# Smaller GpSimd pieces, one softmax for twelve token tiles, and one-hot comparisons inside a down projection

## The diff under test

GpSimd's subtraction of each of the 16 weight pieces (1,360 columns) is issued as eight instructions of 170 columns. The first layer's softmax is done in two parts, tiles 0 to 3 and 4 to 15: the largest and second choice for all twelve come at the end of pair 0, and their shares in pair 1. The first down projection moves from behind shared step 11 to behind step 7; VectorE makes the 32 lane comparisons in it, eight ahead of each of its four accumulations, in place of sixteen behind step 6 and sixteen behind step 7. The three tile comparisons go one each behind steps 8, 9 and 10, in place of all behind 8; the inverse and the slot tokens move from step 10 to 12, the table of experts from 9 to 14.

```diff
@@ -59,6 +59,7 @@
     FLAT = NEXP * WE
     NP = NT
     PIECE = FLAT // NP
+    SHARES = 8
     K_TOP = 2
     TILES = (N * K_TOP + E * (P - 1)) // P
     PAD = E // 2
@@ -69,7 +70,7 @@
     ST = SF // P + 1
     SR = [P] * (ST - 1) + [REST]
     EARLY = 3 * ST
-    DOWN = {2 * ST - 1: 0, EARLY - 1: 1, EARLY + 1: 2}
+    DOWN = {ST + 1: 0, EARLY - 1: 1, EARLY + 1: 2}
     WARM = 14
     SCALED = {EARLY + 1: (0, 1), EARLY + 3: (2,), B * ST - 1: (3,)}
     ROW = 2 * D
@@ -282,7 +284,7 @@
         s_put = [sem(f"s_put{c}") for c in range(2)]
         s_yg = [sem(f"s_yg{c}") for c in range(B)]
         SMALL = 16 * 5
-        PARTS = [slice(0, TPB), slice(TPB, 2 * TPB), slice(2 * TPB, NT)]
+        PARTS = [slice(0, TPB), slice(TPB, NT)]
         ALL = slice(0, NT)
         block = ctx.enter_context(nc.Block())
 
@@ -434,8 +436,11 @@
 
             for i in range(NP):
                 pool.wait_ge(sm["s_pcsc"], i + 1)
-                nc.gpsimd.tensor_tensor(w1s[:, LO, i * PIECE:(i + 1) * PIECE], piece[:, i % 2],
-                                        w1s[:, HI, i * PIECE:(i + 1) * PIECE], ALU.subtract).then_inc(sm["s_pclo"], 1)
+                for n in range(SHARES):
+                    part = slice(n * PIECE // SHARES, (n + 1) * PIECE // SHARES)
+                    at = slice(i * PIECE + part.start, i * PIECE + part.stop)
+                    ins = nc.gpsimd.tensor_tensor(w1s[:, LO, at], piece[:, i % 2, part], w1s[:, HI, at], ALU.subtract)
+                ins.then_inc(sm["s_pclo"], 1)
 
             pool.wait_ge(sm["s_tok"], 16 * B)
             pool.wait_ge(sm["s_rowid"], 1)
@@ -530,8 +535,8 @@
                 nc.scalar.activation(flat(wls[:, b, HI]), wl[:, b % 2], ACT.Copy).then_inc(sm["s_wlhi"], 1)
 
             for m in range(TWO):
-                if m == 1 or m == 2:
-                    exps(m, PARTS[m], 1.0 / (SH0 * SW))
+                if m == 1:
+                    exps(1, PARTS[1], 1.0 / (SH0 * SW))
                 if m >= 3 and m % 2 == 1:
                     h_hi(1, (m - 3) // 2)
                 split_piece(2 * m)
@@ -546,8 +551,7 @@
                     add_bias(1)
                 if m == 1:
                     act.wait_ge(s_x1[1], 16)
-                if m == 1 or m == 3:
-                    act.wait_ge(sm["s_r0"], 2 + m // 2)
+                    act.wait_ge(sm["s_r0"], 2)
                 if m + 1 < TWO:
                     add_bias(2 * m + 2)
                     add_bias(2 * m + 3)
@@ -579,7 +583,7 @@
             for i in range(EARLY):
                 shared_act(i)
                 if i == ST + 1:
-                    exps(3, ALL, 1.0 / (SH1 * SW))
+                    exps(2, ALL, 1.0 / (SH1 * SW))
 
             def step(s, par):
                 i, q = s + 1, 1 - par
@@ -711,11 +715,11 @@
                                                ALU.mult).then_inc(sm["s_r0"], 1)
 
             def take_logits(layer, part, tiles):
-                dve.wait_ge(sm["s_log"], 5 if layer else part + 1)
+                dve.wait_ge(sm["s_log"], 5 if layer else 2 * part + 1)
                 at = bank[6 + layer][:, tiles.start * E:tiles.stop * E].rearrange("p (t e) -> p t e", e=E)
                 ins = nc.vector.tensor_copy(lg[:, tiles], at)
                 ins.then_inc(sm["s_lg"], 1)
-                dve.wait_ge(sm["s_lg"], 3 * layer + part + 1)
+                dve.wait_ge(sm["s_lg"], 2 * layer + part + 1)
 
             dve.wait_ge(sm["s_const"], 1)
             take_logits(0, 0, PARTS[0])
@@ -779,8 +783,6 @@
                         w0_lo(3)
                     if m == 1 and j == 2:
                         shares0(1, PARTS[1])
-                    if m == 3 and j == 1:
-                        shares0(2, PARTS[2])
                     if j == 0 and m >= 3 and m % 2 == 1:
                         h_lo(1, (m - 3) // 2)
                     if j == 1 and m < B:
@@ -791,15 +793,12 @@
                     wl_lo(m)
                 if m == 0:
                     take_logits(0, 1, PARTS[1])
-                    take_logits(0, 2, PARTS[2])
-                if m < 2:
-                    largest(PARTS[m + 1])
-                if m == 0 or m == 2:
-                    second(PARTS[1 + m // 2])
+                    largest(PARTS[1])
+                    second(PARTS[1])
 
             def shares1():
 
-                dve.wait_ge(sm["s_exp"], 4)
+                dve.wait_ge(sm["s_exp"], 3)
                 link(nc.vector.tensor_tensor(t1[:], oh1[:], oh2[:], ALU.add))
                 link(nc.vector.tensor_tensor(t1[:], ex[:], t1[:], ALU.mult))
                 link(nc.vector.tensor_reduce(S2, t1[:], AX.X, ALU.add))
@@ -836,23 +835,29 @@
                 link(nc.vector.tensor_copy(idx[:], st[:, 7:9]))
                 link(nc.vector.tensor_scalar(idx[:], idx[:], 7, None, ALU.arith_shift_right))
                 link(nc.vector.tensor_copy(slot_hi[:], idx[:].rearrange("p k t -> p (k t)")))
-                link(nc.vector.scalar_tensor_tensor(slot_lo[:], slot_hi[:], -float(P),
-                                                    st[:, 7:9].rearrange("p k t -> p (k t)"), ALU.mult, ALU.add))
+                nc.vector.scalar_tensor_tensor(slot_lo[:], slot_hi[:], -float(P),
+                                               st[:, 7:9].rearrange("p k t -> p (k t)"),
+                                               ALU.mult, ALU.add).then_inc(sm["s_slots"], 1)
+                dve.wait_ge(sm["s_slots"], 1)
 
             def hot_lanes(k):
 
                 dve.wait_ge(sm["s_pclo"], NP)
-                for n in range(k * NT, (k + 1) * NT):
+                for n in range(k * ENTRIES // TPB, (k + 1) * ENTRIES // TPB):
                     nc.vector.tensor_scalar(hot_lo[:, n], lane16[:], slot_lo[:, n:n + 1], None, ALU.is_equal)
 
-            def hot_tiles():
+            def hot_tiles(step):
 
                 shape = [P, ENTRIES, TILES]
-                link(nc.vector.tensor_tensor(hot_hi[:, :, 1], tile16[:].unsqueeze(1).to_broadcast(shape),
-                                             slot_hi[:].unsqueeze(2).to_broadcast(shape), ALU.is_equal))
-                nc.vector.tensor_scalar(hot_hi[:, :, 0], hot_hi[:, :, 1], lane[:, 0:1], None, ALU.mult)
-                nc.vector.tensor_tensor(hot_hi[:, :, 1], hot_hi[:, :, 1], order16[:].unsqueeze(2).to_broadcast(shape),
-                                        ALU.mult).then_inc(sm["s_hot"], 1)
+                if step == 0:
+                    link(nc.vector.tensor_tensor(hot_hi[:, :, 1], tile16[:].unsqueeze(1).to_broadcast(shape),
+                                                 slot_hi[:].unsqueeze(2).to_broadcast(shape), ALU.is_equal))
+                if step == 1:
+                    nc.vector.tensor_scalar(hot_hi[:, :, 0], hot_hi[:, :, 1], lane[:, 0:1], None, ALU.mult)
+                if step == 2:
+                    nc.vector.tensor_tensor(hot_hi[:, :, 1], hot_hi[:, :, 1],
+                                            order16[:].unsqueeze(2).to_broadcast(shape),
+                                            ALU.mult).then_inc(sm["s_hot"], 1)
 
             def slot_tokens():
 
@@ -909,6 +914,8 @@
                     dve.wait_ge(sm["s_cmb"], NT)
                 for q in range(TPB):
                     t = c * TPB + q
+                    if c == 0:
+                        hot_lanes(q)
                     dve.wait_ge(sm["s_dn"], t + 1)
                     nc.vector.scalar_tensor_tensor(x1[:, t], bank[4 + q][:, 0:D], 1.0 / (SA * SW), x1[:, t],
                                                    ALU.mult, ALU.add).then_inc(sm["s_acc"], 1)
@@ -927,14 +934,12 @@
                     groups()
                 if i == 5:
                     slots()
-                if i == 6 or i == 7:
-                    hot_lanes(i - 6)
-                if i == 8:
-                    hot_tiles()
-                if i == 9:
+                if 8 <= i < 11:
+                    hot_tiles(i - 8)
+                if i == 12:
+                    slot_tokens()
+                if i == 14:
                     tile_experts()
-                if i == 10:
-                    slot_tokens()
                 if i in DOWN:
                     accumulate(DOWN[i])
 
@@ -1060,7 +1065,7 @@
                 pe.wait_ge(sm["s_comb"], (m + 1) * 2 * E)
                 if m == 0:
                     pe.wait_ge(sm["s_bias"], 2)
-                    pe.wait_ge(sm["s_lg"], 3)
+                    pe.wait_ge(sm["s_lg"], 2)
                 else:
                     pe.wait_ge(sm["s_trlo"], m)
                 for a in range(2):
@@ -1130,11 +1135,11 @@
                         if part[0] == 0:
                             if c == 0:
                                 pe.wait_ge(sm["s_rows"], NT)
-                                pe.wait_ge(sm["s_hot"], 1)
+                                pe.wait_ge(sm["s_slots"], 1)
+                            else:
+                                pe.wait_ge(sm["s_acc"], (c - 1) * TPB + q + 1)
                                 if q == TPB - 1:
```

(4 more changed lines are left out.)

## The computation

```python
def reference(x, cond_8, ...):
    # layer 0
    w_bot = einsum('bg,got->bot', cond_8, weight * mask)
    h = einsum('bnt,bot->bno', x, w_bot) + bias
    probs = softmax(h @ router_w.T)
    topk_vals, topk_idx = top_k(probs, 2)
    topk_w = topk_vals / (topk_vals.sum(-1) + 1e-6)
    x = x + (( (h @ expert_w)[topk_idx] + probs[topk_idx]) * topk_w).sum()
    # layer 1
    h = x @ W_base.T + b_base + 2.0 * lora(x, As, Bs, cond_8)
    shared = sum(silu(h @ sg[i]) * (h @ su[i]) @ sd[i] for i in range(2))
    probs = softmax(h @ gate_w)
    w, sel = top_k(probs, 2); w = w / w.sum()
    routed = sum(w[e] * (silu(h @ eg[e]) * (h @ eu[e]) @ ed[e]) for e in sel)
    return x + shared + routed
```

## The kernel as it stood

| what | value |
|---|---|
| median of 3 runs | 402.48 us (402.94, 396.69, 402.48) |
| profiled execution, its own time | 396.08 us, span 394.3 us |
| TensorE busy | 366.0 us (93%) |
| VectorE busy | 252.2 us (64%) |
| ScalarE, GpSimd busy | 166.6 us, 138.3 us |
| from 35 to 70 us | TensorE busy 29.53 of 35.00 us, VectorE 33.43 |
| from 70 to 98 us | TensorE busy 26.12 of 28.00 us, VectorE 26.36, mean granted clock 0.97 |
| from 172 to 200 us | TensorE busy 21.91 of 28.00 us, VectorE 21.55, mean granted clock 0.94 |

### One profiled run, no edit

The page is one execution under the profiler, slowest core; times in us unless marked ns, Lnnn a source line. Parts: engine busy times, 40 slices in busy tenths (PEclk is TensorE's granted clock), DMA queues, the critical chain, the costliest instruction groups (busy, mean ns, idle before and its releaser), DMA issues.

```text
span 394.3 us, 7801 instructions
## 1 busy us (share of the span) xinstructions
PE 366.0 (93%) x2671; PEld 223.2 (57%) x2672; DVE 252.2 (64%) x619; ACT 166.6 (42%) x287; POOL 138.3 (35%) x129
## 2 busy tenths in 40 slices
PE   7998996998999999966999899999999999999992
PEld 2344443453455454522655577777777777776561
DVE  1368999998755655788735365555555555546574
ACT  1145254647567557525324033333333333333460
POOL 3000252521535322000100145555555555521643
PEclk9999999899999999998999999999999999999997
DMA  7965231323433510000000022222222222213922
GB/s 236 390 256 197 71 93 59 132 72 125 141 107 121 155 59 23 25 30 0 2 27 1 15 64 78 77 77 80 80 80 80 80 80 80 80 41 97 352 112 107
DMA packets 18037, 39.24 MB, mean 100 GB/s; under 512 B 2976, under 2 KB 9376, under 8 KB 17888
## 3 DMA queue, kind: packets, MB, share of 16 engines
q1 hardware_dynamic: 13552, 28.71, 21.7%
q0 software_dynamic: 3744, 10.23, 8.4%
q10 hardware_dynamic: 720, 0.02, 0.1%
HBM read 29.65 MB, written 9.31 MB: 99 GB/s over the span
## 4 chain that ended last, share of the span: by engine, by line
PE 71%; DVE 19%; ACT 3%; issue 3%; DMA 2%; POOL 1%; POOLq 0%; ACTq 0%; SPq 0%; DVEq 0%
PE bank L993 56%; PE bank L1140 7%; PE bank L1237 3%; DVE x L772 3%; PE bank L1221 2%; PE bank L1009 2%; DVE prod L898 2%; DMA x<-wc 2%; DVE x L886 1%; DVE w0s L642 1%; ACT acts L577 1%; DVE oh L682 1%; DVE hs L630 1%; DVE acts L903 1%; ACT sil L567 1%
## 5 line engine op out<-in xcount | busy, mean ns | idle before, releaser
L993 PE MATMUL bank<-w0s,hs 128*128 128x512 f16 x384 | 87.6, 383 | 5.5 <-DVE x L772 4.6
L437 POOL TENSOR_TENSOR w1s<-piece,w1s 128x1360 f16<-128x1360 f32 x16 | 44.3, 2779 | 102.8 <-ACT piece L526 102.8
L993 PE MATMUL bank<-w1s,rT 128*128 x468 | 76.2, 313 | 1.5 <-DVE rT L957 1.5
L446 POOL DMA_INDIRECT rows<-token_store,row_in x39 | 37.9, 971 | 94.8 <-PE bank L1221 49.9
L993 PE MATMUL bank<-hs,w1s 128*128 128x512 f16 x264 | 61.0, 386 | 6.3 <-DVE prod L898 6.3
L993 PEld LDWEIGHTS bank<-w0s,hs 128*128 128x128 f16 x384 | 37.1, 99 | 49.5 <-DVE x L772 6.2
L772 DVE SCALAR_TENSOR_TENSOR x<-bank,coef,x 128x256 f32<-128x256 f32 x128 | 54.4, 477 | 15.8 <-PE bank L993 15.4
L993 PEld LDWEIGHTS bank<-w1s,rT 128*128 128x128 f16 x468 | 44.0, 98 | 22.0 <-issue 2.0
L451 POOL DMA_INDIRECT results<-yb,row_out x39 | 38.5, 987 | 37.0 <-ACT yb L601 37.0
L993 PEld LDWEIGHTS bank<-hs,w1s 128*128 128x128 f16 x264 | 25.2, 99 | 37.5 <-DVE prod L898 8.6
L993 PE MATMUL bank<-w1s,aT 128*128 (+1 forms) x351 | 44.8, 272 | 0.8 <-DVE aT L950 0.8
(11 more groups left out here) (149 smaller groups left out, 423.6 us busy)
## 6 DMA issues: line engine op xcount, KB each, us to landing
piece<-w SPq DMA_DIRECT2D x16, 680.0 KB, 3.9
w1s<-results SPq DMA_DIRECT2D x6, 512.0 KB, 9.2
x<-wc SPq DMA_DIRECT2D x4, 512.0 KB, 6.7
w1s<-xT SPq DMA_DIRECT2D x4, 512.0 KB, 10.3
w1s<-w SPq DMA_DIRECT2D x4, 512.0 KB, 8.9
token_store<-xrow SPq DMA_DIRECT2D x4, 512.0 KB, 2.9
out<-x SPq DMA_DIRECT2D x8, 256.0 KB, 2.3
x<-x SPq DMA_DIRECT2D x1, 1536.0 KB, 10.6
```

Source lines behind the costliest of these rows:

```text
L437: nc.gpsimd.tensor_tensor(w1s[:, LO, i * PIECE:(i + 1) * PIECE], piece[:, i % 2], w1s[:, HI, i * PIECE:(i + 1) * PIECE], ALU.subtract).the ...
L446: pool.indirect_dma_start(rows[:, i % 2], None, token_store, bass.IndirectOffsetOnAxis(row_in[:, i:i + 1], 0)).then_inc(s_row[i % 2], 16)
L993: mm = nc.tensor.matmul(out_ap, l, r, start=(i == 0), stop=(i == len(terms) - 1))
```

## On the chip

The kernel now needs 3.9% less time.

The changed kernel took 382.79 us, the kernel before 400.41 us beside it (medians of four executions each: 382.60 to 386.35 and 396.69 to 402.94). The ratio is 0.9611, with a 95% interval from 0.9498 to 0.9724. The profiled executions took 382.96 us (span 380.9) and 396.08 us (span 394.3).

What follows compares the result with a forecast made beforehand. TensorE was taken to bound the kernel, with the change acting where it waits for VectorE: 402.5 - 6.5 (first stretch) - 5 (second) = 391, put at 390 us as both may give back nearly all; range 383 to 395.

Steps and rivals of the forecast that it cites:

- both places: The first layer's expert sums (35 to 98 us) and the shared steps before the first down projection (163 to 190 us).
- First stretch: First layer's expert sums, 35 to 98 us: 5.5 us of about 7.9 us waits go, plus 1 us of slower matmuls.
- Slow matmuls: First layer: 36 matmuls took 9.23 us after the 3 us wait, 7.8 at other groups' pace; 1 us expected to go.
- 9 us less VectorE work: Fewer softmax parts take some 9 us from VectorE in pairs 1 to 3, adding about 1.1 to pairs 0 and 1.
- Second stretch: Shared steps, 163 to 190 us: down projection covers 5.7 us of product waits, perhaps 1.6 of slow matmuls; net 5 us.
- the 12 slow matmuls: Behind the second stretch's product waits: 12 in 4.32 us, elsewhere 2.76; their 1.6 us may go too.
- The new waits: Second stretch: about 1 us for slots ahead of the down projection, 1 us at steps 12 and 13 for products.
- Slot tokens: After the second stretch: finish near 200 us in place of 195, gather needed at about 216, so nothing lost.
- The feared way to slower: First stretch: GpSimd's eight instructions stall VectorE repeatedly, late twelve-tile softmax delays pair 0; loss cancels second's gain, 403 us.

## Afterwards

### Why the prediction was right on the way and short in size

The forecast was 390 us, with a range of 383 to 395, and the time was 382.79 us against 400.41, a hair under the range's lower end. Direction and both places were right; the size was underestimated, 12.5 us from the 402.5 us it started at where 17.6 us came off the 400.41.

- **The main cause.** In the first layer TensorE waited for VectorE, and VectorE waited for GpSimd. Six of the eight whole subtractions of 2.8 us that GpSimd made between 38 and 98 us held up a VectorE instruction that reads two operands from SBUF, or a scaling of an SBUF tile (0.22 us became 2.81, 0.34 became 2.54), among the softmax chains and the expert sums. With seven eighths of each subtraction left out of the kernel before and nothing moved, it took 387.25 us in place of 402.56, and the point from which the first layer runs without waits (a group of transposes at 98.76 us, called the landmark here) came 8.9 us earlier. The whole change brings it 8.0 us earlier, out of 13.4 us between the two profiles. The other 5.4 us are the down projection's: with it and the comparisons moved alone, the stretch from the landmark to the second down projection is 109.22 us in place of 114.61, and the same 109.25 us in the changed kernel.

- **First stretch, forecast 6.5 us, measured 8.0.** The prediction counted about 7.9 us of TensorE's waits and let 5.5 go. The waits add up to 7.3 us (4.6 for sums, 1.2 for rows, 0.9 for low parts, 0.6 for the low-rank sum); its 2.1 us for the last two were too high. 1.4 us are left, so 5.9 went. Slow matmuls gave 1.3 us (36 took 7.93 us in place of 9.23; the prediction named 7.8 as their pace), where 1.0 was put. The sum had no term for the last 0.8 us. Some 0.5 of them come with the waits: each costs about 0.16 us beside its listed idle time (12 matmuls to the start of the next took 3.36 us, of which 2.59 are their pace and 0.61 the listed wait), and of six waits three are left. Another 0.3 are eight transposes behind the copied rows, 0.44 us to the next start in place of 0.72.

- **The mechanism in the first stretch, right but with no word on how its two parts combine.** The prediction named shorter stalls and 9 us less VectorE work side by side and gave them one common gain. In large part they replace one another: relative to 98.76 us, the landmark came 5.4 us earlier with the new softmax and whole subtractions (93.39), 4.9 us with eighths and the old softmax (93.83; by estimate near 6.6 without a stretch of slow clock), and 8.0 us with both. The likely reading is that VectorE is late by a certain amount when TensorE needs a bank, and whichever part makes up for it first leaves little for the other; no run tests this apart. In time, each of those two kernels lost only 2.4 to 2.8 us against the changed one, while taking out both cost 12.1 us (394.85 against 382.79).

- **Second stretch, forecast 5 us, measured 5.4.** The 8.7 us of the down projection did cover VectorE's lane comparisons (four groups of eight, 1.39 us each), and the 12 slow matmuls went back from 4.32 to 2.76 us. The new waits came nearly as forecast, 1.1 us for the slots and 0.9 us for a product at step 12, with 0.4 us more at step 17. With the three tile comparisons left together behind step 8 the stretch grew by 1.0 us, so the moved down projection, with the lane comparisons in it, carries the other 4.3.

- **Slot tokens: nothing lost, as forecast, but the times were off.** The prediction had them finish near 200 us in place of 195 and the gather needed at 216. The row numbers that they give were ready at 192.1 us, earlier than the 195.1 of the kernel before. They come two steps later and behind a down projection, but the stretch begins 8 us earlier and waits less. The first routed transposes start at 208.65 us, so the time between the two shrank from 27.0 to 16.6 us and was still enough: behind the second down projection both kernels take 180.93 us.

- **The term that was missing: what an execution loses to the clock.** The two profiles differ by 13.1 us in their own times, the medians by 17.6, so 4.5 us of the gain are in neither stretch. The sum took the gain from one profile (396.08 us, clock 0.985) and subtracted it from a median of 402.48 us. The kernel before differs from execution to execution with the granted clock: 396.4 us at 0.985, 398.16 at 0.981, 402.56 at 0.972. The changed kernel's were 382.6 us at 0.995 and, once, 386.35 at 0.986. With the moves alone, one profile shows four stretches of matmuls at 1.2 GHz behind waits, worth 6.3 us, where the profile of the kernel before has two, worth 2.9 us, and that of the changed kernel none from 30 to 210 us. Such a stretch also shifts VectorE against GpSimd: with the moves alone one of them was followed by a wait of 1.8 us that is 0.9 us in the kernel before. A kernel with fewer waits has fewer places for it, so the likely reading is that the change took away clock loss that the one profile of before mostly didn't contain. That the clock level goes with the time is shown; that each fall was triggered by the wait ahead of it follows only from their order, and why one execution falls and another doesn't is open.

- **The feared way to slower did not come.** The prediction's strongest way to 403 us was that eight small GpSimd instructions stall VectorE again and again. They do hold it, but briefly: the scaling of 0.34 us takes 0.35 to 0.63 us, and GpSimd's eight instructions take 3.78 us in place of 2.77 for one (the first eight, beside a long VectorE instruction, 4.82), and TensorE's waits for the sums still fell from 4.6 to 1.2 us.

### What to carry to other kernels

When a VectorE instruction takes many times its usual duration, look at what GpSimd runs at that moment. If the two end together, or VectorE's ends one usual duration behind GpSimd's, shorten GpSimd's instructions or move them: cutting one into eight cost a third more GpSimd time and took the longest stall from 2.6 us to 0.3. Two cures for the same lateness don't fully add up, so subtract what the first has already repaired before giving the second a price. And take a gain and its base from the same execution; a kernel with many short waits of TensorE may lose several more microseconds to the clock in its usual execution than in the one that was profiled.

### What the runs showed of the hardware

- A VectorE instruction can be held until the GpSimd instruction under way ends, but not every kind is. The sums with one operand in PSUM stayed 0.4 us apart while GpSimd was busy from 51.86 to 57.41 us; the scaling from SBUF behind them took 1.91 us and ended about when GpSimd did. The Trainium skill says the same in "SBUF — State Buffer", section "Who interferes with whom": the pair of ports that VectorE and GpSimd share is taken for a whole instruction, by VectorE operations in a two-port mode or with two SBUF inputs, while one with at most one SBUF input outside those modes doesn't contend. The eight sums and the comparison with two SBUF inputs (0.22 us became 2.81) agree; the scaling has one SBUF input, and that it runs in a two-port mode is shown by no run here.
- Issued back to back, eight GpSimd subtractions of 170 columns take 3.78 us and one of 1,360 takes 2.77 us where VectorE doesn't hold them, so each of the seven extra instructions costs about 0.14 us (1.01 / 7).
- TensorE's granted clock fell to 1.2 GHz behind waits of 1.2, 1.6, 1.8, 2.2 and 3.0 us, but not behind every one of such a length: behind waits of 1.7 and 1.8 us in the kernel before, 12 matmuls took their usual 2.76 us, and behind the next, of 2.2 us, they took 4.32. The same 24 matmuls behind the same 1.6 us wait took 5.34 us in five of the seven profiles, at a granted clock of 1.00 from 30 to 38 us, and 6.99 and 7.03 us in the other two, at 0.79.
